# Batch 0 of a fused attention and expert kernel: third chunk's norms, base activation, weight splits and second rope in another order

## The edit

All edits are in batch 0, in the order of calls on ScalarE, VectorE and GpSimd, and in the waits that go with it. VectorE splits chunk 1 of the norms ahead of and between the statistics of chunk 2, and adds the second v bias ahead of chunk 2's norms. GpSimd waits for chunk 2's norms before it splits the u weights, now in two halves. ScalarE drops three waits at the head of its stage 1 to a later place, and runs chunk 2's evictions and the base activation after two v activations instead of three. In stage 2 the second half's q rope comes one step earlier, the last two v splits two steps later, and the ow split three steps later on VectorE.

```diff
--- before.py
+++ after.py
@@ -676,8 +676,11 @@
             bias_row()
             first_rate(2)
             pool.wait_ge(uvw_u_hi, 1)
-            nc.gpsimd.tensor_tensor(uvw_lo[:, :, 0:E], uvw_raw[:, :, 0:E], uvw_hi[:, :, 0:E].bitcast(f32),
-                                    ALU.subtract).then_inc(uvw_u_split, 1)
+            pool.wait_ge(first_hat, 3)
+            for half in range(2):
+                es = slice(half * E // 2, (half + 1) * E // 2)
+                nc.gpsimd.tensor_tensor(uvw_lo[:, :, es], uvw_raw[:, :, es], uvw_hi[:, :, es].bitcast(f32),
+                                        ALU.subtract).then_inc(uvw_u_split, 1)
             first_shortcut_rates()
             pool.wait_ge(rope_loaded, 32)
             pool.wait_ge(col_loaded, 16)
@@ -818,20 +821,20 @@
 
             def first_stage1():
 
-                act.wait_ge(uvw_u_split, 1)
-                act.wait_ge(uvw_b_split, 1)
-                act.wait_ge(uvw_v_split, 2)
                 first_v_tile(0)
                 first_v_tile(1)
-                first_v_tile(2)
                 first_xn(2)
                 first_base_half(0)
+                act.wait_ge(uvw_v_split, 2)
+                act.wait_ge(uvw_b_split, 1)
+                act.wait_ge(uvw_u_split, 2)
                 first_u_tile(0)
                 first_u_tile(1)
+                first_v_tile(2)
+                first_u_tile(2)
                 first_v_tile(3)
+                first_u_tile(3)
                 high(0, 0, q_staged, tq, q_hi, q_hi_ready)
-                first_u_tile(2)
-                first_u_tile(3)
                 first_v_tile(4)
                 high(0, 0, k_staged, tk, k_hi, k_hi_ready)
                 first_v_tile(5)
@@ -885,10 +888,9 @@
                         for t in range(TH):
                             shortcut(b, (n - 1) * TH + t)
                     if n == 3 and is_first(b):
+                        high(0, 1, q_staged, tq, q_hi, q_hi_ready)
                         act.wait_ge(ow_loaded, 16)
                         nc.scalar.activation(ow_hi[:, :, :], ow_raw, ACT.Copy).then_inc(ow_hi_ready, 1)
-                    if n == 4 and is_first(b):
-                        high(0, 1, q_staged, tq, q_hi, q_hi_ready)
                     if n == 9:
                         for e in range(KE):
                             o_high(b, 0, e)
@@ -1087,12 +1089,16 @@
                     last = nc.vector.bn_aggr(mv[:, t, :], raw6[:, t, :])
                 last.then_inc(stats_ready, 1)
 
-            def first_stats(c):
-
-                a, b = chunk_tiles[c]
+            def first_raw_stats(a, b):
                 for t in range(a, b):
                     last = nc.vector.bn_stats(raw6[:, t, :], xin[:, t, :])
-                last.then_inc(first_raw, 1)
+                return last
+
+            def first_stats(c):
+
+                a, b = chunk_tiles[c]
+                if c < 2:
+                    first_raw_stats(a, b).then_inc(first_raw, 1)
                 dve.wait_ge(first_raw, c + 1)
                 for t in range(a, b):
                     last = nc.vector.bn_aggr(mv[:, t, :], raw6[:, t, :])
@@ -1111,13 +1117,12 @@
                                                    ALU.subtract, ALU.mult)
                 last.then_inc(first_hat, 1)
 
-            def first_xn_low(c):
+            def first_xn_low(c, k):
                 a, b = chunk_tiles[c]
-                for k in range(KH):
-                    dve.wait_ge(first_staged, KH * c + k + 1)
-                    nc.vector.tensor_tensor(xn_lo[:, k, a * P:b * P], chunk_copy[c][k],
-                                            xn_hi[:, k, a * P:b * P].bitcast(f32), ALU.subtract
-                                            ).then_inc(first_ready, 1)
+                dve.wait_ge(first_staged, KH * c + k + 1)
+                nc.vector.tensor_tensor(xn_lo[:, k, a * P:b * P], chunk_copy[c][k],
+                                        xn_hi[:, k, a * P:b * P].bitcast(f32), ALU.subtract
+                                        ).then_inc(first_ready, 1)
 
             def first_v_bias(i):
                 dve.wait_ge(uv_done, first_done(f"v{i}"))
@@ -1241,28 +1246,29 @@
 
             def first_stage1():
                 first_v_bias(0)
+                first_v_bias(1)
                 first_hats(2)
                 dve.wait_ge(uvw_b_hi, 1)
                 nc.vector.tensor_tensor(uvw_lo[:, :, 2 * E:], uvw_raw[:, :, 2 * E:],
                                         uvw_hi[:, :, 2 * E:].bitcast(f32), ALU.subtract).then_inc(uvw_b_split, 1)
-                first_v_bias(1)
                 first_v_bias(2)
+                first_v_bias(3)
                 first_v_low(0)
-                first_v_bias(3)
                 first_v_low(1)
-                first_v_low(2)
-                first_xn_low(2)
+                first_xn_low(2, 0)
+                first_xn_low(2, 1)
                 dve.wait_ge(rope_loaded, 32)
                 rope_q(0, 0)
+                first_v_low(2)
+                first_v_bias(4)
+                rope_q_sum(0, 0)
                 first_v_low(3)
-                rope_q_sum(0, 0)
-                first_v_bias(4)
+                first_v_bias(5)
                 low(0, 0, q_hi_ready, tq, q_hi, q_lo, q_ready)
-                first_v_bias(5)
+                first_v_bias(6)
                 first_v_low(4)
-                first_v_bias(6)
+                first_v_bias(7)
                 first_v_low(5)
-                first_v_bias(7)
                 dve.wait_ge(bias_loaded, 16)
                 dve.wait_ge(flat_built, 2)
                 scaled(0, 0)
@@ -1310,20 +1316,20 @@
                         if n < 15:
                             scaled(b, n + 1)
                         kn_low(b, n)
-                    if n in (1, 2):
-                        if is_first(b):
-                            first_v_low(n + 5)
-                        else:
-                            v_low(b, n + 5)
+                    if n in (1, 2) and not is_first(b):
+                        v_low(b, n + 5)
+                    if n == 1 and is_first(b):
+                        rope_q(0, 1)
                     if n == 2 and is_first(b):
-                        rope_q(0, 1)
+                        rope_q_sum(0, 1)
                     if n == 3 and is_first(b):
-                        rope_q_sum(0, 1)
-                    if n == 4 and is_first(b):
+                        low(0, 1, q_hi_ready, tq, q_hi, q_lo, q_ready)
+                    if n in (3, 4) and is_first(b):
+                        first_v_low(n + 3)
+                    if n == 7 and is_first(b):
                         dve.wait_ge(ow_hi_ready, 1)
                         nc.vector.tensor_tensor(ow_lo[:, :, :], ow_raw, ow_hi[:, :, :].bitcast(f32),
                                                 ALU.subtract).then_inc(ow_split, 1)
-                        low(0, 1, q_hi_ready, tq, q_hi, q_lo, q_ready)
                     if n == 9:
                         gate_low(b, 0)
                     if n == (11 if ahead else 10):
@@ -1497,10 +1503,14 @@
             nc.vector.tensor_tensor(uvw_lo[:, 0, E:2 * E], uvw_raw[:, 0, E:2 * E], uvw_hi[:, 0, E:2 * E].bitcast(f32),
                                     ALU.subtract).then_inc(uvw_v_split, 1)
             first_hats(1)
-            first_xn_low(0)
+            first_xn_low(0, 0)
+            first_xn_low(0, 1)
+            first_xn_low(1, 0)
             dve.wait_ge(xin_loaded, 16)
+            first_raw_stats(TH, TH + 2)
+            first_xn_low(1, 1)
+            first_raw_stats(TH + 2, TT).then_inc(first_raw, 1)
             first_stats(2)
-            first_xn_low(1)
             dve.wait_ge(col_loaded, 16)
             dve.wait_ge(vb_loaded, 16)
             first_stage1()
@@ -1632,6 +1642,7 @@
                 first_uv("u0")
                 pe.wait_ge(v_biased, 1)
                 first_uv("u1")
+                pe.wait_ge(uvw_u_split, 2)
                 pe.wait_ge(v_biased, 2)
                 first_uv("u2")
                 pe.wait_ge(v_biased, 3)
```

More of the change, by code:

```diff
@@ L1088, in stats @@
                 last.then_inc(stats_ready, 1)
+            def first_raw_stats(a, b):
+                for t in range(a, b):
+                    last = nc.vector.bn_stats(raw6[:, t, :], xin[:, t, :])
+                return last
             def first_stats(c):
                 a, b = chunk_tiles[c]
-                for t in range(a, b):
-                    last = nc.vector.bn_stats(raw6[:, t, :], xin[:, t, :])
-                last.then_inc(first_raw, 1)
+                if c < 2:
+                    first_raw_stats(a, b).then_inc(first_raw, 1)
                 dve.wait_ge(first_raw, c + 1)
```

## The computation

```python
xn = layernorm(layernorm(x)) * ln_w + ln_b
uv = silu(xn @ uv_w.T + uv_b)                  # 256 -> 512 (u) + 512 (v) + 128 (base)
u, v, base = uv[..., :E], uv[..., E:2*E], uv[..., 2*E:]
base = rope(base[:, :, None, :] * gamma + beta)  # gives q and k, 128 wide
q, k = base[:, :, 0, :], base[:, :, 1, :]
kernel = square(relu(q @ k.T / sqrt(128) + bias[j - i]))
out = u * (kernel @ v) @ o_w.T + o_b + shortcut
x = x + layernorm(out)
# second layer: layernorm, a 256x256 product, 8 experts 256->1024->256 with gelu, a last
# 256x256 product with gelu; x = x + layernorm(...)
```

## The kernel as it stood

| what | value |
|---|---|
| time, median of 3 runs | 649.9 us (649.37 to 650.59) |
| profiled execution: its own time / span of its trace | 650.63 us / 648.6 us |
| busy share of the span: TensorE, VectorE, ScalarE, GpSimd | 95%, 77%, 63%, 48% |
| chain that ended last, by engine | TensorE 65%, VectorE 14%, issue 8%, ScalarE 5%, GpSimd 5%, DMA 2% |
| granted TensorE clock, mean of the span | 0.993 |

### One profiled run, no edit

One profiled execution on the slowest core, in us unless ns is written; L12 is line 12 of the kernel. 1 busy time (PEld: TensorE's weight loads), 2 busy tenths in 40 slices (PEclk: granted clock), 3 DMA queues, 4 the chain that ended last, 5 costly groups with the idle time before them and its releaser, 6 DMA issues.

```text
span 648.6 us, 9918 instructions
## 1 busy us (share of the span) xinstructions
PE 618.2 (95%) x3068; PEld 517.0 (80%) x3068; DVE 499.6 (77%) x921; ACT 405.8 (63%) x698; POOL 309.6 (48%) x341
## 2 busy tenths in 40 slices
PE   7988999999999999999999999999999999999994
PEld 6766788877888777888777888878887787878783
DVE  6789957789867789867889788676777777767755
ACT  4684436574627582727484436688787877888853
POOL 5577403865404865214864003845554453536333
PEclk9989999999999999999999999999999999999998
DMA  7203001003001012001014013333334333434202
GB/s 256 59 1 99 0 1 37 30 1 129 2 1 65 2 34 97 0 0 65 0 62 133 1 50 130 118 110 131 98 131 132 127 129 109 129 131 143 70 1 98
DMA packets 39872, 47.18 MB, mean 73 GB/s; under 512 B 2080, under 2 KB 36640, under 8 KB 39840
## 3 DMA queue, kind: packets, MB, share of 16 engines
q1 hardware_dynamic: 39136, 45.85, 21.7%
q10 hardware_dynamic: 704, 0.93, 0.5%
HBM read 38.00 MB, written 8.78 MB: 72 GB/s over the span
## 4 chain that ended last, share of the span: by engine, by line
PE 65%; DVE 14%; issue 8%; ACT 5%; POOL 5%; DMA 2%; SPq 0%; DVEq 0%; ACTq 0%; POOLq 0%
PE A L59 14%; PE A L61 14%; PE A L60 14%; PE W L59 7%; PE W L60 7%; PE W L61 7%; DVE kt L1239 3%; PE W L1783 2%; DVE xa_lo L1409 2%; ACT kn_hi L788 2%; DMA xin<-in_x 2%; DVE kn_lo L1225 2%; DVE h_lo L1414 1%; POOL tqs L534 1%; POOL xres L578 1%
## 5 line engine op out<-in xcount | busy, mean ns | idle before, releaser
L788 ACT ACTIVATE kn_hi<-kt 128x512 fp32r<-128x512 f32 x64 | 40.4, 632 | 113.4 <-DVE kt L1239 110.6
L59 PE MATMUL A<-kn_hi,v_lo 128*128 128x512 f32 x256 | 100.8, 394 | 4.6 <-DVE kn_lo L1225 4.4
L61 PE MATMUL A<-kn_hi,v_hi 128*128 128x512 f32 x256 | 99.7, 390 | 0.0
L60 PE MATMUL A<-kn_lo,v_hi 128*128 128x512 f32 x256 | 99.7, 389 | 0.0
L649 POOL TENSOR_TENSOR w_lo<-w_raw,w_hi 128x512 fp32r<-128x512 f32 x32 | 45.6, 1427 | 65.6 <-ACT w_hi L990 65.6
L1414 DVE TENSOR_TENSOR h_lo<-h,h_hi 128x512 fp32r<-128x512 f32 x64 | 52.9, 828 | 27.8 <-ACT h L963 27.8
L962 ACT ACTIVATE h_hi<-A,b1c 128x512 fp32r<-128x512 f32 x64 | 44.8, 700 | 35.9 <-PE A L61 27.6
L1234 DVE SCALAR_TENSOR_TENSOR kt<-W,bias 128x512 f32<-128x512 f32 x64 | 43.8, 685 | 28.0 <-PE W L61 28.0
L59 PEld LDWEIGHTS A<-kn_hi,v_lo 128*128 128x128 f32 x256 | 48.0, 188 | 19.0 <-DVE kn_lo L1225 6.3
L1225 DVE TENSOR_TENSOR kn_lo<-kt,kn_hi 128x512 fp32r<-128x512 f32 x64 | 49.5, 774 | 13.6 <-ACT kn_hi L788 10.9
L59 PE MATMUL A<-xa_hi,w_lo 128*128 128x512 f32 x128 | 52.0, 406 | 5.9 <-DVE xa_lo L1409 5.7
(11 more groups left out here) (229 smaller groups left out, 1786.5 us busy)
## 6 DMA issues: line engine op xcount, KB each, us to landing
w_raw<-in_w SPq DMA_DIRECT2D x16, 1024.0 KB, 5.3
xres<-in_x SPq DMA_DIRECT2D x8, 512.0 KB, 3.5
x_dram<-xres SPq DMA_DIRECT2D x8, 512.0 KB, 3.0
xf<-x_dram SPq DMA_DIRECT2D x16, 256.0 KB, 3.8
xr<-x_dram SPq DMA_DIRECT2D x16, 256.0 KB, 2.9
out<-xr SPq DMA_DIRECT2D x14, 256.0 KB, 2.3
xin<-in_x SPq DMA_DIRECT2D x3, 1024.0 KB, 5.6
xin<-in_x SPq DMA_DIRECT2D x2, 256.0 KB, 3.7
```

The costliest lines, as they stand in the source:

```text
L59: nc.tensor.matmul(out, w_lo, x_hi, start=start, stop=False)
L60: nc.tensor.matmul(out, w_hi, x_lo, start=False, stop=False)
L61: return nc.tensor.matmul(out, w_hi, x_hi, start=False, stop=stop)
L788: nc.scalar.activation(kn_hi[:, n % KR, :], kt[:, n % 2, :], ACT.Copy).then_inc(kn_hi_ready, 1)
```

## Forecast, written ahead of the run

The prediction put TensorE 5.3 us ahead but took VectorE to bound the sum: 5.2 us less at the sixth `kn_lo`, of which it kept 4.8, giving 645.1 us, range 643.3 to 647.8.

## Measured

New time over old: 1.0052, so slower.

| | before | changed |
|---|---|---|
| time, median of 5 runs | 649.94 us (649.37 to 650.59) | 653.47 us (652.43 to 653.85) |
| span of the profiled execution | 648.6 us | 651.6 us |
| VectorE's idle time before the statistics of batch 1 | none | 5.09 us |
| TensorE's waits for `kn_lo` in the first 100 us | 2.4 us, 3 times | 8.1 us, 5 times |

The ratio is 1.0052 (95% interval 1.0037 to 1.0067): slower by about 3.5 us where 4.8 us less was forecast.

What follows compares the result with a forecast made beforehand.

Steps and rivals of the forecast that it cites:

- The early waits: Head of batch 0: TensorE's 0.98 us wait vanishes, norms take about 1.5 us, chunk 2's transposes start 1.4 us earlier.
- The wait for k: Batch 0, after TensorE's u products: base activation near 21 us, four earlier, so the 2.13 us wait nearly closes.
- The clock: TensorE behind the wait for k: clock of 0.86 over ten microseconds, costing about 1.8 us, goes with that wait.
- The ow split: VectorE up to 65 us: the 1.75 us split leaves this stretch, so the sixth `kn_lo` comes about 5.2 us earlier.
- The strongest way to end slower: Stage 2: rope ahead of third `kn` step opens gaps near 2 us, clock drops; about 651.5 us; slower 0.04.

## Review

### Why the prediction missed

**The main cause.** The change puts the last two v splits of batch 0 two steps later. SyncE waits for the last of them before it fetches the residual rows and, behind those in the same queue, batch 1's tokens. The token load was so issued at 59.5 us instead of 52.5, and landed at 66.1 us instead of 60.3. VectorE, which the change had brought 4.1 us ahead by then, wanted the tokens at about 61 us and stood idle for 5.09 us, and TensorE behind it for 4.45 us. With the compute order of the change and only that load issued ahead of the wait, the kernel took 647.29 us (ratio to before 0.9958); with the load held it took 653.47 us (ratio 1.0052). The other way round, the kernel before with only those two splits late took 652.75 us against 649.81. The cause is shown in both directions.

The Trainium skill ("DMA: Bandwidth & Descriptors", "Anatomy of one DMA — SWDGE (gpsimd) path") notes, in a section on transfers that GpSimd issues, that the DMA engines wait on no semaphore and that any such wait is passed on the issuing sequencer, before dispatch. The trace of SyncE's queue agrees: it stood for 41.4 us at the v split, and both loads were issued within 0.5 us of its end.

**Which step failed.** The prediction summed the change up by VectorE alone: what comes earlier on it, 5.2 us at the sixth `kn_lo`, was said to stay, less 0.4 us. The move of the two v splits has no term in that sum, and neither has the wait of another engine's queue for them: both were put at nothing without a reason. The runs showed about 6.2 us in their place (653.47 against 647.29 us). Before, the tokens landed at 60.3 us for a use at 65.1 us, a slack of 4.8 us. The landing moved 5.8 us later and the use 4.0 us earlier, 9.8 us together, which leaves a wait of about 5.0 us; measured were 5.09. The sign was lost in this step: with the load early the changed kernel is inside the forecast range (643.3 to 647.8 us). Being 2.2 us above the forecast of 645.1 us comes from other terms, told below.

**The early waits: near in size, less sure than they look.** Forecast were the end of the 0.98 us wait, norms of about 1.5 us, statistics that end 0.4 us later, and transposes 1.4 us earlier. Measured were no such wait, 1.37 us, 0.75 us and 1.40 us. But two executions were compared. The kernel before with late v splits has the head of before, and in its profiled execution the tokens were there 1 us sooner, the 0.98 us wait was absent and the transposes started at 18.15 us instead of 18.99; with the new order they started at 16.86 to 17.82 us in six kernels. Its norms took 3.45 us as before, so that part is the change's.

**The wait for k: right.** Forecast were a base activation near 21 us and a wait of 2.13 us nearly closed; measured were 21.39 us and 0.30 us. With stage 1's edits alone the kernel took 646.74 us against 649.81, so 3.1 us is what the head of the batch is worth. Its profiled execution is 4.2 us shorter than the profiled one of before, but that one ran 0.7 us above its own median and this one 0.3 us below.

**The clock: it recovers, but was priced too high.** The prediction priced the low clock from 40 to 50 us at 1.8 us on TensorE and expected it to go with the wait for k. With the wait closed the clock was 1.00 there; but so it was in the kernel before with late v splits, behind a wait of 2.17 us, so the link to that wait is not shown. The price can be read: from the first scores to the eleventh `kn_lo` the kernel before, at 0.86 in that stretch, took 44.39 us, and the kernel with stage 1's edits alone, which has the same order in stage 2 and a clock of 1.00 throughout, 44.12 us. In the kernel before TensorE had made up its delay by 55.73 us, where it waited for `kn_lo` again. Of the 1.8 us some 0.3 us are left.

**The ow split: the stretch was cut too short.** The prediction let VectorE bound the time up to 65 us and took the split's 1.75 us out of it for nothing in return. With stage 1's edits and the split alone moved to step 7, the sixth `kn_lo` did start 5.5 us earlier than before, but the eleventh only 4.1 us earlier, just as without the move; 646.76 us against 646.74. VectorE works almost without a gap on to 85 us in the kernel before, and the split took 1.2 us in that later stretch. In the changed kernel even the sixth `kn_lo` came only 4.1 us earlier, not 5.2: VectorE's first `kn_lo` was 3.3 us ahead where 3.7 were forecast, and the stretch from there to the sixth was 0.8 us shorter. Behind it two parts add up: the tokens put the statistics 1.08 us later than before, the split adds 1.22 us, and the eleventh `kn_lo` starts 2.3 us late, a lag still of 2.3 us at 350 us. The chain of waits names TensorE in that stretch, which restarts at a clock of 0.83; no run tells the two apart there.

**The strongest way to end slower was the wrong one.** The prediction named the rope one step earlier, with gaps near 2 us and a low clock, for a time of 651.5 us. The gaps came: 2.28 us in the changed kernel, 2.9 us with stage 1's edits and only the rope moved, where the clock fell to 0.70 for ten microseconds. That kernel took 646.98 us against 646.74 without the early rope; its profiled execution, the slowest of five, took 647.65. So the gaps and the low clock are real, and they cost a few tenths of a microsecond by the medians and about 1 us in one execution. A likely part of why an earlier rope buys nothing, seen in the rows but not tested by a run, is that it meets GpSimd's half of the work. GpSimd's multiplication of `tqs` and VectorE's squaring in the changed kernel:

```profile
46.01 1.67 POOL L534 TENSOR_TENSOR tqs<-tqs,sinT 128x512 f32<-128x512 f32 x1 [0.36 <-DVE tqs L1199]
46.45 1.77 DVE L1244 SCALAR_TENSOR_TENSOR kt<-kt 128x512 f32<-128x512 f32 x1
```

The same squaring took 0.68 us at 58.99 us, when GpSimd was idle. The Trainium skill ("SBUF — State Buffer", "SBUF: two separate sides") has a VectorE operation with two inputs in SBUF and a GpSimd operation that reads SBUF share one port pair, which whoever starts first holds for its whole instruction. By that rule the squaring would wait until 47.68 us and end 0.6 to 0.7 us later, near 48.3 us; it ended at 48.22 us, which fits within the rough ends of GpSimd's rows.

**Left open.** The kernel with both the rope early and the ow split late, v splits in place, took 647.93 us (646.99 to 648.94), about 1 us more than with either alone (646.98 and 646.76). In its profiled execution the scores began at 35.59 us, against 34.60 and 34.99 us in those two with the same order ahead of them, so 0.6 to 1.0 us arose before the edits that set them apart; with that spread no cause is claimed. Of the 3.0 us between the two spans 2.3 us arise in batch 0. The last 0.7 us arise after 450 us, where VectorE's wait for an expert's tokens grew from 1.49 us to 3.44 us. That wait is no proof of a cause: it was 2.80 us with stage 1's edits alone, and there the lead of 4.26 us at 455 us was the same at the end.

### What to carry to other kernels

Before moving an operation that signals a semaphore, list every engine that waits on that count, the queues that issue transfers above all: in this kernel a wait at the head of SyncE's queue held every load behind it, also the 1 MB of tokens that needed nothing from it, and two splits of 0.68 us each so moved the time by 6.2 us. Compare each load's landing with its first use, and take off both how much later it lands and how much earlier the user arrives. And a bounded stretch ends where the bounding engine first idles, not where the last wait of its neighbour is seen: here a split moved inside it was worth nothing (646.76 against 646.74 us).

### What the runs showed of the hardware

Waits of TensorE of much the same length were followed by a low granted clock in some runs and not in others: 2.13 us by 0.86 (kernel before, 40 to 50 us), 2.31 us by 0.83 (tokens fetched first, 50 to 60 us), 2.87 us by 0.83 (v splits back), but 2.28 us (changed kernel) and 2.17, 2.27 and 2.48 us (the kernel before with late v splits) by 1.00 throughout. A price for the clock after one such wait is therefore a price for one execution. The load of 1 MB of tokens took 6.6 to 8.0 us from issue to landing in seven kernels, where it followed 0.5 MB of residual rows in the same queue, and 5.7 us in the one where it went alone and first.
